# Reordered VectorE and ScalarE lists at the opening and the close of layer 0 of a four-layer graph network

**Profiler page.** One profiled execution on the slowest core, in us unless ns is written; L12 is line 12 of the kernel. 1 busy time (PEld: TensorE's weight loads), 2 busy tenths in 40 slices (PEclk: granted clock), 3 DMA queues, 4 the chain that ended last, 5 costly groups with the idle time before them and its releaser, 6 DMA issues.

```text
span 286.7 us, 6165 instructions; the slowest of 8 cores (285.8 to 286.7 us)
## 1 busy us (share of the span) xinstructions
PE 263.1 (92%) x1852; PEld 190.3 (66%) x1852; DVE 227.1 (79%) x685; ACT 215.4 (75%) x653; POOL 146.0 (51%) x281
## 2 busy tenths in 40 slices
PE   6989989999999999999999899999999999767860
PEld 5768658777777778777766565565666667545640
DVE  1377877698878997878787659986798999979883
ACT  1285968778789788977896735789878886787864
POOL 1132620732805848045087286646566657276874
PEclk9999999999999999999999999999999999999996
DMA  6999997000000000000035123033322112312313
GB/s 152 265 286 233 214 224 261 3 0 2 1 3 0 2 1 2 0 2 1 3 73 76 27 47 74 2 73 74 63 49 40 38 38 41 72 38 56 129 62 123
DMA packets 32257, 20.46 MB, mean 71 GB/s; under 512 B 26336, under 2 KB 28768, under 8 KB 31840
## 3 DMA queue, kind: packets, MB, share of 16 engines
q1 hardware_dynamic: 32224, 20.06, 29.3%
HBM read 11.67 MB, written 2.10 MB: 48 GB/s over the span
## 4 chain that ended last, share of the span: by engine, by line
issue 35%; POOLq 20%; POOL 17%; PE 13%; DMA 4%; DVE 4%; SPq 3%; ACT 2%; ACTq 0%; DVEq 0%
PE bank L88 8%; DMA s_x<-in_x 4%; POOLq L915 4%; POOLq L372 3%; POOLq L370 3%; POOL n_shift L917 3%; POOLq L358 3%; POOL a_xb L339 2%; POOLq L354 2%; PE bank L1417 2%; POOL n_y L1563 2%; POOL a_w_raw L1531 2%; POOLq L374 2%; PE bank L1427 2%; POOL s_x L375 2%
## 5 line engine op out<-in xcount | busy, mean ns | idle before, releaser
L446 ACT ACTIVATE bank<-bank,a_negmax 128x128 f32<-128x128 f32 x128 | 44.2, 358 | 8.4 <-DVE a_negmax L576 8.4
L353 POOL TENSOR_TENSOR a_gate<-a_exp_adj,s_adj 128x256 f32<-128x256 f32 x8 | 6.5, 810 | 63.1 <-ACT a_exp_adj L439 63.1
L588 DVE SCALAR_TENSOR_TENSOR a_prob<-bank,a_weight,a_gate 128x128 f32<-128x128 f32 x128 | 36.0, 343 | 1.1
L810 PE MATMUL bank<-a_w_out,a_ctx_t 128*128 128x256 f32 x128 | 30.9, 384 | 1.2 <-issue 1.2
L446 ACT ACTIVATION_READ_ACCUMULATOR bank<-bank,a_negmax 128x1 f32 x128 | 28.7, 224 | 0.0
L576 DVE TENSOR_REDUCE a_negmax<-bank 128x4 f32<-128x512 f32 x32 | 20.5, 683 | 7.6 <-PE bank L772 7.4
L810 PEld LDWEIGHTS bank<-a_w_out,a_ctx_t 128*128 128x128 f32 x128 | 23.5, 193 | 4.6 <-issue 1.4
L88 PE MATMUL bank<-a_xt_hi,a_w_hi 128*128 128x256 f16 x96 | 26.3, 274 | 0.0
L88 PE MATMUL bank<-a_xt_lo,a_w_hi 128*128 128x256 f16 x96 | 26.2, 273 | 0.0
L88 PE MATMUL bank<-a_xt_hi,a_w_lo 128*128 128x256 f16 x96 | 26.2, 273 | 0.0
L923 ACT ACTIVATE s_x<-n_y,n_shift,n_rstd 128x256 f32<-128x256 f32 x41 | 23.9, 591 | 1.1 <-POOL n_shift L917 1.1
(11 more groups left out here) (209 smaller groups left out, 788.2 us busy)
## 6 DMA issues: line engine op xcount, KB each, us to landing
a_xt<-in_xt SPq DMA_DIRECT2D x8, 256.0 KB, 12.4
s_x<-in_x SPq DMA_DIRECT2D x2, 1024.0 KB, 14.3
result<-s_x SPq DMA_DIRECT2D x7, 256.0 KB, 2.2
a_w_raw<-in_w_qkv SPq DMA_DIRECT2D x4, 256.0 KB, 5.1
s_adj_t<-in_adj_t SPq DMA_DIRECT2D x1, 1024.0 KB, 17.5
s_adj<-in_adj SPq DMA_DIRECT2D x1, 768.0 KB, 17.1
a_w_raw<-in_w_qkv SPq DMA_DIRECT2D x1, 512.0 KB, 8.9
a_w_out<-in_w_out SPq DMA_DIRECT2D x1, 512.0 KB, 9.7
```

Source lines behind the costliest of these rows:

```text
L446: last = nc.scalar.activation(block, block, ACT.Exp, bias=self.negmax[s][:, c:c + 1], accum_out=self.rowsum[s][:, c:c + 1])
L588: last = nc.vector.scalar_tensor_tensor(out=self.prob[s][:, c, :], in0=self.ps_score[s][:, c * N:(c + 1) * N], scalar=self.weight[s][:, c: ...
L810: last = nc.tensor.matmul(self.ps_out[:, 0:D], self.ctx_t[:, c, :], self.w_out[:, c, :], start=c == 0, stop=c == HEAD_PAIRS - 1)
```

**Starting point.**

| what | value |
|---|---|
| median of 3 runs | 288.69 us (288.68 to 304.75) |
| profiled execution, its own time | 288.55 us |
| profiled span, slowest core | 286.7 us |
| spans of the 8 cores | 285.8 to 286.7 us |
| TensorE busy | 263.1 us (92%) |
| VectorE busy | 227.1 us (79%) |
| ScalarE busy | 215.4 us (75%) |
| GpSimd busy | 146.0 us (51%) |

**Computes.**

```python
qkv = (x @ W_qkv).reshape(B, N, HEADS, 3, DIM_HEAD)
dots = einsum('bhid,bhjd->bhij', q, k) * scale
attn = softmax(dots) * LA + LG * adj + LD * exp(-dist)     # dist is adj here
out = einsum('bhij,bhjd->bhid', attn, v) -> (B, N, 512)
x = layernorm(x + out @ W_out + b_out)
x = layernorm(x + relu(concat([x, (adj @ x) / deg]) @ W1.T))   # layer 1
# layer 2: H = sum over k of Xk @ Wk[k] + bk[k], Xk diffused by normalized A*exp(leaky_relu(...))
# layer 3: softmax attention over neighbours, elu; each layer ends in x = layernorm(x + layer(x))
```

**Change tried.** No arithmetic is changed; instructions move within the lists of VectorE and ScalarE.

- Slot 0, ScalarE: the high halves of x of pair 2 and of two weight blocks stand ahead of the exponentials of graph 1 and no longer at the slot's end. The sum of the V weights' magnitudes moves to slot 1, ahead of the copy of V0.
- Opening, VectorE: `scale_back` of pair 2 stands behind the maxima of graph 1 and no longer ahead; low halves of weights go behind the weighing of graph 1 or, one of them, to slot 1 behind the maxima. The magnitude of x of pair 3 goes behind the weighing.
- Slot 1, VectorE: the largest magnitude of x of pair 3 is taken back ahead of the weighing of graph 2 and no longer behind it.
- Slot 14, VectorE: the residual of graph 13 stands ahead of the weighing of graph 15 and no longer behind it.
- Layer 2's low half of weight a, the inverse for its weight b, and the inverse degrees move from slot 13 to slot 12 of VectorE; ScalarE's high half of weight b moves from slot 14 to 13, that of layer 3's weight from 13 to 11.

```diff
--- before.py
+++ after.py
@@ -485,9 +485,15 @@
         if r == 0 and 0 < g and m + 2 < PAIRS_OF_GRAPHS:
             self.copy_x_hi(act, m + 2)
         self.copy_prob_t(act, g, 0)
+        if g == 1:
+            self.sum_v(act)
         if pieces[0]:
             self.copy_piece(act, *pieces[0])
         self.copy_prob_t(act, g, 1)
+        if g == 0:
+            self.copy_x_hi(act, 2)
+            self.copy_w_hi(act, *WEIGHT_ORDER[2])
+            self.copy_w_hi(act, *WEIGHT_ORDER[3])
         if g == 2:
             self.copy_w_hi(act, *WEIGHT_ORDER[4])
         if g in self.uppers:
@@ -509,11 +515,6 @@
         beside(1)
         if r == 0 and m + 1 < PAIRS_OF_GRAPHS:
             self.exp_of_adj(act, m + 1)
-        if g == 0:
-            self.copy_x_hi(act, 2)
-            self.copy_w_hi(act, *WEIGHT_ORDER[2])
-            self.copy_w_hi(act, *WEIGHT_ORDER[3])
-            self.sum_v(act)
         for pair in Feed.EARLY.get(g, ()):
             self.feed.round(act, pair)
 
@@ -668,8 +669,6 @@
         self.magnitude_x(dve, 2)
         self.largest_x(dve, 2)
         self.scale_x(dve, chain, 2)
-        self.scale_back(dve, 2, slice(0, V))
-        self.copy_w_lo(dve, 1)
 
     def vector(self, dve, chain, g, beside=lambda stage: None):
         m, r = divmod(g, 2)
@@ -679,20 +678,29 @@
         if g + 1 < G:
             self.maximum(dve, g + 1, 0)
             self.maximum(dve, g + 1, 1)
-        if r == 0 and m + 3 < PAIRS_OF_GRAPHS:
+        if g == 0:
+            self.scale_back(dve, 2, slice(0, V))
+            self.copy_x_lo(dve, 2)
+        elif r == 0 and m + 3 < PAIRS_OF_GRAPHS:
             self.magnitude_x(dve, m + 3)
-        if g >= 1 and r == 1:
+        if g == 1:
+            self.copy_w_lo(dve, 3)
+        residual_first = r == 1 or g == G - 2
+        if g >= 1 and residual_first:
             self.residual(dve, chain, g - 1)
+        if g == 1:
+            self.largest_beside(dve, g)
         if g + 1 < G:
             self.weigh(dve, chain, g + 1, 0)
             self.weigh(dve, chain, g + 1, 1)
-        if g >= 1 and r == 0:
+        if g >= 1 and not residual_first:
             self.residual(dve, chain, g - 1)
         if g == 0:
-            self.copy_x_lo(dve, 2)
+            self.magnitude_x(dve, 3)
+            self.copy_w_lo(dve, 1)
             self.copy_w_lo(dve, 2)
-            self.copy_w_lo(dve, 3)
-        self.largest_beside(dve, g)
+        if g != 1:
+            self.largest_beside(dve, g)
         if g == 1:
             self.largest_w(dve, V)
             self.scale_w(dve, chain, V)
@@ -703,8 +711,9 @@
         if r == 1 and m + 3 < PAIRS_OF_GRAPHS:
             self.scale_x(dve, chain, m + 3)
             self.scale_back(dve, m + 3, slice(0, 3))
-        if g == G - 3:
+        if g == G - 4:
             self.invert_degrees(dve, chain)
+            self.after.after.lower_a(dve, chain)
         for pair in Feed.EARLY.get(g, ()):
             self.feed.rest(dve, pair)
 
@@ -1211,7 +1220,7 @@
         before.after = self
         self.prod_done = sem("prod_done")
         layer0.uppers[12] = lambda act: self.wa.upper(act, self.nc)
-        layer0.uppers[14] = lambda act: self.wb.upper(act, self.nc)
+        layer0.uppers[13] = lambda act: self.wb.upper(act, self.nc)
 
     def sync(self, sp):
         d, given = self.sh.dram, self.given
@@ -1246,6 +1255,7 @@
         self.beyond.sum_products(dve, chain)
 
     def shift_of(self, dve, chain):
+        self.beyond.w.invert(self.nc, chain)
         self.wb.magnitudes(self.nc).then_inc(self.w_most, 1)
 
     def make_shift(self, dve, chain):
@@ -1273,16 +1283,18 @@
         nc.gpsimd.tensor_tensor(self.prod[:], self.prod[:], self.given["bv"][:], ALU.mult).then_inc(self.prod_done, 1)
 
     def split_a(self, dve, chain):
-        self.beyond.w.invert(self.nc, chain)
         self.make_shift(dve, chain)
 
     def split_b_high(self, dve, chain):
         pass
 
     def split_b_low(self, dve, chain):
+        pass
+
+    def lower_a(self, dve, chain):
+        self.wb.invert(self.nc, chain)
         self.wa.low(dve, self.nc, chain)
         self.nc.vector.memset(self.row[:], 0.0).then_inc(self.w_ready, 1)
-        self.wb.invert(self.nc, chain)
 
     def lower_b(self, dve, kt):
 
@@ -1464,7 +1476,7 @@
                   "pos_done stored").split())
         self.even_done = sem("even_done")
         before.beyond = self
-        layer0.uppers[13] = lambda act: self.w.upper(act, self.nc)
+        layer0.uppers[11] = lambda act: self.w.upper(act, self.nc)
         sh.spread.weights[W3] = self.w, self.w_most, 1
         feed.projected.append(self.w_done)
```

**Estimate beforehand.** The prediction took TensorE to bound layer 0; 1.3 us from the opening and 0.8 us from the close made 2.1 us, with a little more from graph 15's earlier maxima: 286.4 us, range 284.8 to 288.0 us.

**Outcome.** Faster: a run takes 1.2% less time than it did.

| what | before | after |
|---|---|---|
| median time, first set of runs | 288.69 us (3 runs) | 286.42 us (5 runs) |
| ratio to the kernel before, 95% interval | | 0.9884 [0.9841, 0.9927] |
| mean span of the 8 cores in the profile | 286.3 us | 283.6 us |

The medians here count every execution, while the ratios and their intervals leave out those that took some per cent longer, with a lower granted clock on one die. The three lowest times are 288.68, 288.69 and 290.7 us before and 285.89, 285.96 and 286.42 us after. The middle ones lie 2.73 us apart, and the spans fell by 2.7 us, a ratio of 0.9905; the ratio of the runs is lower, with one time before, 290.7 us, standing 2 us above the other two. In a later session the kernel before took 288.99 us (16 runs).

A forecast was written before the change was run, and what follows sets the result against it.

The forecast's parts named there:

- The general claim: Layer 0 between opening and close: TensorE is always busy, so only shortening its idle time, nearly all at the ends, gains.
- Opening, forecast 1.3 us: Start of layer 0: 1.06 us at the turn of V's magnitudes plus 0.2 us at graph 1, together 1.3 us gained.
- The term for the take-back: Slot 1: taking back pair 3's largest x ahead of weighing graph 2 removes TensorE's whole 1.06 us wait.
- The 0.26 us wait at the turn of graph 1: Opening: TensorE's wait for the weighted attention of graph 1; 0.2 of the 0.26 us expected to be gained.
- Exponentials of graph 1, forecast a draw: Opening: maxima of graph 1 about 1.2 us sooner, cancelled by about 2.2 us of ScalarE halves ahead of the exponentials.
- Close, forecast a gain of 1.2 us: End of layer 0: the 1.23 us idle at graph 14's output product goes, gaining 1.2 us before costs.
- graph 15's earlier maxima: Close: these were to bring a little more gain on top of the 2.1 us, with no size given.
- The step that named the residual's place: Slot 14: graph 13's residual ahead of weighing graph 15 frees the bank sooner, so the output product's wait goes, 1.2 us.
- Cost of a fuller slot 12: VectorE work ahead of graph 14's maxima lengthens the 0.39 us wait at its second turn by some 0.4 us.

**Why the prediction came out right in its time, and where its steps were off.**

The forecast was 286.4 us, 2.1 us of gain from TensorE's idle time at the two ends; the kernel took 286.42 us, and the cores' spans fell by 2.7 us. The agreement to 0.02 us is luck: the middle one of the three lowest times is 285.96 us, and the terms missed in both directions.

**The main cause.** Two reorderings in VectorE's list removed two waits of TensorE. With these two alone, and no other part of the change, the kernel took 286.12 us against 288.99 us (ratio 0.991 [0.9892, 0.9929]), 2.45 of the 2.72 us that the whole change gained from the scores of graph 1 to the end. Singly, reading back the largest magnitude of x ahead of the weighing of graph 2 gave 287.61 us, and adding the residual of graph 13 ahead of the weighing of graph 15 gave 287.4 us. The general claim, that TensorE is not idle between the ends and a gain at an end carries through, held: from 46 to 150 us TensorE was busy for 103.95 of 104 us before the change (core 7), and the middle of layer 0 (112.32 and 112.38 us) and everything behind the first aggregation (122.88 and 122.87 us) kept their lengths to 0.1 us in the median of the cores whichever part of the change was made. The Trainium skill, "PSUM — Partial Sum Buffer", section "Engine vs sequencer instructions", states that the queues of ScalarE, VectorE and GpSimd are strict FIFO; the traces agree, since a 0.28 us read behind 3 us of weighing held TensorE up until it was reached.

**Opening, forecast 1.3 us, measured 0.92 us (median of the cores; 1.04 us in the mean).** The term for the take-back was mis-sized. The wait of 1.06 us was read on the slowest core, and there one 2-column instruction of VectorE had taken 1.23 us, as it met an add of GpSimd (told in the last section). On the seven other cores the wait was 0.73 to 0.76 us at the matmul (the weight load ahead of it stood idle for 0.98 to 1.01 us), and the same stretch took 17.23 us on the slowest core but 16.45 us in the median. The 0.26 us wait at the turn of graph 1, of which 0.2 us were to be gained, came of the same meeting: only one other core had a wait there, and on it a small instruction of VectorE had met the same add.

**Exponentials of graph 1, forecast a draw: maxima 1.2 us sooner against 2.2 us of halves on ScalarE.** Slightly worse than a draw. The maxima came 1.2 us sooner only on the slowest core (2.50 us behind the scores of graph 1 before, 1.31 us after); in the median it was 1.48 and 1.31 us. The first exponential began 2.67 us behind the scores after the change (26.11 - 23.44 on core 1), against 2.20 us before in the median. TensorE had other products to do, and no wait at the turn of graph 1 came of it on seven of eight cores. The moves in the opening are not free, though: with all of them made and the take-back left behind the weighing, the opening was 0.28 us longer than before, since a low half of weights (about 1.15 us) now delays the weighing of graph 2; moving the take-back hides this.

**Close, forecast a gain of 1.2 us, measured 1.66 + 0.07 us.** Two sizes were off. The gap was read from the matmuls (1.23 us idle), while the weight load ahead of them had stood idle for 1.44 us, and with the residual moved alone the stretch shrank by 1.39 us; and graph 15's earlier maxima removed a further 0.27 us at its first turn, which the forecast named without giving it a size. The step that named the residual's place as what removes the wait was true but not the only way: with the residual left behind the weighing and the other pieces moved, the same stretch took 7.20 us, just as with all of the change, because the bank came free 0.07 us before it was wanted. The removal of this wait has two causes, each enough; only the 0.27 us need the moved pieces.

**Cost of a fuller slot 12, forecast 0.4 us, measured 0.06 us.** This term was too large. VectorE did take on the low half (now 1.50 us for its two pieces, beside GpSimd's work) and the inverses ahead of the maxima of graph 14, and its 0.81 us of idle time there was filled as forecast, but the wait at the second turn of graph 14 grew only from 0.39 to 0.49 us; the stretch up to the scores of graph 15 grew by 0.06 us in the median. ScalarE's exponentials began 2.94 us behind the scores of graph 14 after the change (146.34 - 143.40) and 2.20 us before (146.58 - 144.38); VectorE had waited 0.62 us for the residual of graph 12 before, and this wait took up most of it: that residual began 3.25 us behind the scores before (147.63 - 144.38) and 3.42 us after (146.82 - 143.40).

The total came so near because the terms missed in both directions: 0.4 us too much in the opening, 0.5 us too little at the output product, 0.3 us too much cost in slot 12. Which of the pieces moved out of the last slots brings the 0.27 us, or frees the bank early enough by itself, stays open.

**What to carry to other kernels.**

When the bounding engine waits for a small read or add of another engine, look at what stands ahead of it in that engine's list, and at whether that other engine has an idle moment (here 1.43 us, waiting for exponentials) in which it costs nothing; moving two such instructions was worth 0.9% here, and all the other, larger moves 0.1% on top (0.27 us). Measure a wait on several cores before it goes into a sum: on the slowest core here it was 1.06 us and on the seven others 0.73 to 0.76 us, as VectorE had met an add of GpSimd there. And undo a move inside the full change as well as make it alone: only the pair of runs shows that two moves remove the same wait.

**What the runs showed of the hardware that was not expected.**

**A small VectorE instruction that waits for an add of GpSimd, and shows it as its own length.** Two kinds of tensor-scalar, of 2 to 4 columns and with their factor in SBUF, took 0.21 to 0.23 us with GpSimd idle. In the six traces (48 cores) 208 of them began while GpSimd's add of the output bias (about 1.26 us) ran with at least 0.25 us of it left. All 208 ended 0.02 to 0.03 us behind the end of that add, and so took up to 1.31 us. Other small instructions that began beside the same add kept their length: 150 reciprocals of 4 columns took 0.14 to 0.18 us, and 10 tensor-scalars of one column and without a factor in SBUF took 0.15 us. From the kernel before, VectorE and GpSimd on core 7, the same VectorE instruction on core 0, and the second kind on core 0:

```profile
23.88 1.23 DVE L567 TENSOR_SCALAR a_back<-a_w_back,a_x_scale 128x2 f32<-128x2 f32 x1
23.81 1.26 POOL L339 TENSOR_TENSOR a_xb<-s_x,a_b_out 128x512 f32<-128x512 f32 x1 [5.45 <-DMA s_x<-in_x]
...
23.89 0.21 DVE L567 TENSOR_SCALAR a_back<-a_w_back,a_x_scale 128x2 f32<-128x2 f32 x1
...
27.14 1.04 DVE L584 TENSOR_SCALAR a_weight<-a_weight,a_row_lambda 128x4 f32<-128x4 f32 x1
26.89 1.27 POOL L339 TENSOR_TENSOR a_xb<-s_x,a_b_out 128x512 f32<-128x512 f32 x1 [8.51 <-DMA s_x<-in_x]
```

In the opening GpSimd's add waits for the load of x, and in the kernel before it began at 22.50 us on one core and at 27.88 us on another; so the meeting strikes some cores and not others. Near 97 us it struck all eight cores of the kernel before, and the tensor-scalar took 1.29 to 1.31 us. In the opening, with the take-back behind the weighing, it cost TensorE 0.8 us where it struck the first of the two kinds for 1.23 us (17.23 and 17.25 against 16.45 us), and 0.3 to 0.6 us where it struck the second for 1.0 to 1.2 us; with the take-back first it cost at most 0.16 us.

**VectorE's halves take longer beside GpSimd.** One low half of weights (128x512, two inputs in SBUF) took 0.74 us with GpSimd idle and 1.10 to 1.16 us in the 14 cases in which it began 0.66 to 0.71 us into the same add of GpSimd. Core 1 after the change, GpSimd and VectorE:

```profile
33.97 1.26 POOL L339 TENSOR_TENSOR a_xb<-s_x,a_b_out 128x512 f32<-128x512 f32 x1
...
34.64 1.14 DVE L646 SCALAR_TENSOR_TENSOR a_w_lo<-a_w_raw,a_w_inverse,a_w_hi 128x512 f16<-128x512 f32 x1
```

On core 1 of the kernel with all but the two moves, the same instruction began at 34.89 us, when GpSimd's add had ended (33.58 + 1.26 = 34.84 us):

```profile
34.89 0.74 DVE L646 SCALAR_TENSOR_TENSOR a_w_lo<-a_w_raw,a_w_inverse,a_w_hi 128x512 f16<-128x512 f32 x1
```

The Trainium skill, "SBUF — State Buffer", section "SBUF: two separate sides", states that a VectorE operation with two SBUF inputs and a GpSimd operation that reads SBUF exclude each other from a shared pair of ports. The traces agree: all 14 ended 0.55 us behind the end of the add, and where the add had 0.12 us left or none, the instruction took 0.74 us. No run here took GpSimd's add away alone.
